# Keys as three bf16 parts, each neighbour tile gathered once into a ring, and norms and finish over pieces of seven blocks

**Trace summary.** One profiled execution on the slowest core, in us unless ns is written; L12 is line 12 of the kernel. 1 busy time (PEld: TensorE's weight loads), 2 busy tenths in 40 slices (PEclk: granted clock), 3 DMA queues, 4 the chain that ended last, 5 costly groups with the idle time before them and its releaser, 6 DMA issues. The chain is left out here.

```text
span 7604.8 us, 193645 instructions
## 1 busy us (share of the span) xinstructions
PE 5816.0 (76%) x46725; PEld 4891.0 (64%) x46725; DVE 4953.3 (65%) x19172; ACT 3888.9 (51%) x16071; POOL 4756.8 (63%) x5032
## 2 busy tenths in 40 slices
PE   1589999999999958999999999991455555555554
PEld 0278888888888827888888888881333333333332
DVE  3877878777877777787878787776333333333334
ACT  0368888888888835888888888883000000000002
POOL 0077676666676606777667677660677777777771
PEclk9999999999999979999999999995555555555556
DMA  5354444444444435444444444443211111111113
GB/s 127 97 156 150 146 146 149 149 147 145 149 149 148 131 114 155 150 147 146 149 149 148 145 150 149 148 146 102 78 53 53 53 53 53 53 53 53 53 53 110
DMA packets 650004, 895.06 MB, mean 118 GB/s; under 512 B 319407, under 2 KB 448343, under 8 KB 649943
## 3 DMA queue, kind: packets, MB, share of 16 engines
q0 software_dynamic: 214032, 548.99, 24.2%
q1 hardware_dynamic: 435911, 345.37, 15.4%
HBM read 824.77 MB, written 68.91 MB: 118 GB/s over the span
## 5 line engine op out<-in xcount | busy, mean ns | idle before, releaser
L930 POOL DMA_INDIRECT a_got<-source_tab,a_index x3328 | 3159.3, 949 | 1333.6 <-issue 947.6
L968 PE MATMUL a_z_ps<-rel_tabs,a_hot 128*128 128x256 bf16 x16640 | 2372.6, 273 | 58.5 <-DVE a_hot L1082 41.0
L1327 PE MATMUL s_sum_ps<-s_got,s_sel 128*128 128x129 f32 x3328 | 1148.8, 478 | 1117.6 <-DVE s_sel L1343 911.9
L1309 POOL DMA_INDIRECT s_got<-h_tab,s_index x1664 | 1579.2, 949 | 509.1 <-issue 495.6
L1327 PEld LDWEIGHTS s_sum_ps<-s_got,s_sel 128*128 128x128 f32 x3328 | 800.3, 318 | 1466.2 <-DVE acc L1353 705.5
L968 PEld LDWEIGHTS a_z_ps<-rel_tabs,a_hot 128*128 128x128 bf16 x16640 | 1457.4, 98 | 244.3 <-issue 70.1
L1353 DVE TENSOR_TENSOR acc<-acc,s_sum_ps 128x129 f32 x1664 | 482.3, 290 | 1324.4 <-PE s_sum_ps L1327 1205.4
L1102 DVE SCALAR_TENSOR_TENSOR acc<-acc,a_shrink,a_sum_ps 128x129 f32 x3328 | 1148.2, 345 | 182.8 <-PE a_sum_ps L951 22.5
L1110 DVE SCALAR_TENSOR_TENSOR a_unread<-a_z_ps,a_bend 128x128 bf16<-128x128 f32 x3328 | 813.4, 284 | 578.8 <-PE a_z_ps L977 574.6
L1057 ACT ACTIVATE a_unread<-a_z_ps 128x128 bf16<-128x128 f32 x3328 | 871.1, 267 | 581.5 <-PE a_z_ps L977 551.7
L1419 ACT ACTIVATE f_x_now<-acc 128x128 f32<-128x128 f32 x1 | 0.3, 309 | 2178.1 <-DVE acc L1444 2178.1
(11 more groups left out here) (195 smaller groups left out, 4244.3 us busy)
## 6 DMA issues: line engine op xcount, KB each, us to landing
a_row_sb<-row_tab SPq DMA_DIRECT2D x418, 512.0 KB
a_got<-source_tab,a_index POOLq DMA_INDIRECT x3328
s_got<-h_tab,s_index POOLq DMA_INDIRECT x1664, 2.5
source_tab<-n_out SPq DMA_DIRECT2D x196, 128.0 KB, 1.7
own_tab<-n_out SPq DMA_DIRECT2D x196, 64.0 KB, 1.5
m_own<-own_tab SPq DMA_DIRECT2D x28, 448.0 KB, 3.6
a_gate<-gate_tab SPq DMA_DIRECT2D x416, 8.0 KB
skip_tab<-l_other SPq DMA_DIRECT2D x1, 6272.0 KB, 23.6
```

The source lines that it names most:

```text
L930: pool.indirect_dma_start(got[:, g, j, :, :].rearrange("p f d -> p (f d)"), None, C.source_tab, bass.IndirectOffsetOnAxis(ap=index[:, par, ...
L968: pe.matmul(z_ps[g % 2][:, j, :], hot[:, g // 2, pack, g % 2 * GROUP + j, :], C.rel_tabs[:, n, :, :].rearrange("p f d -> p (f d)"), start= ...
L1309: pool.indirect_dma_start(got[:, g, j, 0:D], None, C.h_tab, bass.IndirectOffsetOnAxis(ap=index[:, par, n:n + 1], axis=0)).then_inc(got_in[ ...
L1327: mm = pe.matmul(sum_ps[j // 2][:, j % 2, 0:AW], sel[:, g % 2, j, :], got[:, g, j, :], start=True, stop=True)
```

**Starting point.**

| what | before |
|---|---|
| median time (3 runs) | 7610.72 us (7609.56 to 7613.16) |
| the profiled execution's time | 7606.68 us |
| span of the profile | 7604.8 us |
| mean granted TensorE clock | 0.834 |
| busy, TensorE / VectorE / ScalarE / GpSimd | 76% / 65% / 51% / 63% |
| attention, two layers, roughly | 400 to 2650 us and 2880 to 5165 us |
| neighbour sums, roughly | 5354 to 7441 us |

**Reference program.**

```python
h = relu(layernorm(x))
for l in range(2):                                   # attention layers
    xj, xi = h[src], h[dst]
    z = leaky_relu(concat([xj, rf, xi]) @ A1_w[l] + A1_b[l], 0.2)
    alpha = segment_softmax(z @ A2_w[l] + A2_b[l], dst, n)
    msg = (alpha * gate)[:, None] * ((xj @ Wv_w[l] + Wv_b[l]) * rf)
    h = relu(segment_sum(msg, dst, n) + h @ W0_w[l] + W0_b[l])
x = x + h
h = relu(layernorm(x))
mean = segment_sum(h[src], dst, n) / maximum(degree, 1)
return x + relu((h + mean) @ W + b)
```

**Modification.** Five things are changed together.

- `node_tables` splits the key into three bf16 parts (high, middle, low) on ScalarE and GpSimd, and stores them with the value: 320 float32 words for each node in place of 256. There are eight output slots in place of four.
- `attention` adds the key by three bf16 products with a bf16 identity over two steps at once, in place of one float32 product for each step.
- `neighbour_sums` gathers each edge tile once, in tile order, into a ring of 128 slots; the steps read their tile from its slot, whose place TensorE loads into a register. ScalarE waits for the gathers and counts them. VectorE makes selectors one group ahead. `plan_steps` makes a table of tile indices and the slot numbers.
- `layer_norm` becomes `norm_rows`, a pipeline over pieces of seven blocks. In the last norm the second layer's `combine` is part of it, and the skip rows stay in SBUF.
- `finish` becomes a pipeline over pieces of seven blocks: VectorE scales, GpSimd adds, TensorE turns and projects four blocks at a time with the bias as a product, and the output is stored piece by piece.

```diff
+KEY_W = SPLITS * D // 2
+SRC_W = KEY_W + D
+SLOTS = 8
+RING = 128
+SPREAD = BLOCKS - 1
...
 # plan_steps
+            dve.tensor_copy(tile_f[:, :, :], edges[:, :, 0, :]).then_inc(tiles_cast, 1)
+            for c in range(CHUNKS):
+                dve.wait_ge(tile_turned, c + 1)
+                if c >= 2:
+                    dve.wait_ge(tile_stored[c % 2], 16 * (c // 2))
+                dve.tensor_copy(tile_col[:, c % 2, :], tile_ps[c % 2][:, :]).then_inc(tile_copied, 1)
...
 # norm_rows
+            def measure(r):
+                dve.wait_ge(rows_in[r], 32 if r == rounds - 1 else 16)
+                if last:
                     dve.wait_ge(added, r + 1)
+                    s = skip[:, chunk(r), :]
+                    dve.scalar_tensor_tensor(out=s, in0=acc[:, chunk(r), 0:D], scalar=0.0, in1=s, op0=ALU.max,
+                                             op1=ALU.add).then_inc(joined, 1)
+                    dve.wait_ge(joined, r + 1)
+                for b in range(r * per, (r + 1) * per):
+                    dve.bn_stats(stats[:, b, :], skip[:, b, :]).then_inc(counted, 1)
...
+            for n, (r0, r1) in enumerate(spans):
+                for r in range(r0, r1):
+                    measure(r)
+                    if last and r + 2 < rounds:
+                        scale(r + 2)
+                    if n and r == r0:
+                        factors(n - 1)
+                variance(n)
+            factors(len(spans) - 1)
...
 # node_tables
+            def split_key(pair, at):
+                pool.wait_ge(key_high, pair + 1)
+                waits(pool, key_low, pair)
+                pool.tensor_tensor(key_rest[:, :, :], out[:, at:at + 2, KEY], key_part(at, 0), ALU.subtract
+                                   ).then_inc(key_left, 1)
+                pool.wait_ge(key_middle, pair + 1)
+                pool.tensor_tensor(key_part(at, 2), key_rest[:, :, :], key_part(at, 1), ALU.subtract
+                                   ).then_inc(key_low, 1)
...
 # attention
-        got = K.sb("got", [P, GPB, GROUP, 2, D])
+        got = K.sb("got", [P, GPB, GROUP, SRC_W])
...
-                        for j in range(GROUP):
+                        for j in range(0, GROUP, 2):
                             pe.wait_ge(got_in[g * GROUP + j], k * 16 + 16)
-                            last_mm = pe.matmul(z_ps[g % 2][:, j, 0:D], C.ident[:, :], got[:, g, j, 0, :],
-                                                start=False, stop=True, skip_group_check=True)
+                            pe.wait_ge(got_in[g * GROUP + j + 1], k * 16 + 16)
+                            for s in range(SPLITS):
+                                last_mm = pe.matmul(z_ps[g % 2][:, j:j + 2, 0:D], C.ident_b[:, :],
+                                                    got[:, g, j:j + 2, s * D // 2:(s + 1) * D // 2].bitcast(BF16),
+                                                    start=False, stop=s == SPLITS - 1, skip_group_check=True)
...
 # neighbour_sums, GpSimd
+            def emit(k, i):
+                pool.wait_ge(index_in[i % 2], (k - i % 2) * 8 + 16)
                 for g in range(GPB):
+                    waits(pool, landed, k * BATCH + (g * GROUP + GROUP - BATCH))
+                    wait_alone(pool, pair_summed, k * (BATCH // 2) + (g * GROUP + GROUP + SPREAD + 1 - RING) // 2, passed)
                     for j in range(GROUP):
                         n = g * GROUP + j
                         pool.indirect_dma_start(
+                            got[:, i * BATCH + n, 0:D], None, C.h_tab,
+                            bass.IndirectOffsetOnAxis(ap=index[:, i % 2, n:n + 1], axis=0)).then_inc(got_in[n], 16)
...
 # neighbour_sums, TensorE
+                wait_alone(pe, tabs_in[par], k0 * 16 + 32, passed)
                 for g in range(GPB):
+                    slot = fetch_values(pe, blk[:, par, 1, :], g * GROUP, 0, (RING - 1) * AW)
+                    last = g * GROUP + GROUP - 1
+                    need = pe.value_load(blk[0:1, par, 2, last:last + 1], min_val=1, max_val=EDGE_TILES)
+                    wait_alone(pe, sel_ready, k * GPB + (g + 1), passed)
+                    wait_alone(pe, landed, need, passed)
                     for j in range(GROUP):
                         n = g * GROUP + j
-                        pe.wait_ge(got_in[n], k * 16 + 16)
                         if j % 2 == 0:
                             waits(pe, step_added, k * BATCH + (n - 2))
+                        mm = pe.matmul(sum_ps[j // 2][:, j % 2, 0:AW], sel[:, g % 2, j, :],
+                                       ring[:, bass.ds(slot[j], AW)], start=True, stop=True)
...
 # finish, GpSimd
+            for r in range(rounds):
+                pool.wait_ge(scaled, r + 1)
+                pool.wait_ge(h_in[r % 4], 16 * (r // 4 + 1))
+                a = acc[:, chunk(r), 0:D]
+                pool.tensor_tensor(a, a, h[:, r % 4, :, :], ALU.add).then_inc(mixed, 1)
...
 # finish, TensorE
+            for u, (r, b, count) in enumerate(groups):
+                if u + 1 < len(groups):
+                    turn(u + 1)
+                if u >= 2:
+                    pe.wait_ge(finished, u - 1)
+                pe.matmul(out_ps[u % 2][:, 0:count, :].rearrange("p a d -> p (a d)"), C.ones[0:1, :],
+                          bias[0:1, 0:count, :].rearrange("p a d -> p (a d)"), start=True, stop=False,
+                          skip_group_check=True)
+                pe.wait_ge(copied, u + 1)
+                for j in range(count):
+                    mm = pe.matmul(out_ps[u % 2][:, j, :], xt[:, u % 2, j, :], w[:, :], start=False, stop=True,
+                                   skip_group_check=True)
+                mm.then_inc(projected, 1)
...
 # gnn
-                combine(nc, C, layer)
-        layer_norm(nc, C, "l1_", x, True)
+                if layer + 1 < LAYERS:
+                    combine(nc, C, layer)
+        C.skip = K.sb("skip", [P, BLOCKS, D])
+        norm_rows(nc, C, "l1_", x, True)
```

More of the change, by code:

```diff
@@ L198, in plan_steps @@
         first_ps = [K.ps(f"first_ps{i}", [P, P]) for i in range(2)]
+        tile_ps = [K.ps(f"tile_ps{i}", [P, P]) for i in range(2)]
         padded = K.sem("padded")
@@ L221, in plan_steps @@
         last_ready = K.sem("last_ready")
+        tiles_cast = K.sem("tiles_cast")
+        tile_turned = K.sem("tile_turned")
+        tile_copied = K.sem("tile_copied")
+        tile_stored = [K.sem(f"tile_stored{i}") for i in range(2)]
         block = K.block()
@@ L306, in _ @@
                       start=True, stop=True).then_inc(turned, 1)
+            pe.wait_ge(tiles_cast, 1)
+            for c in range(CHUNKS):
+                if c >= 2:
+                    pe.wait_ge(tile_copied, c - 1)
+                pe.transpose(tile_ps[c % 2][:, :], tile_f[:, c, :], C.ident[:, :]).then_inc(tile_turned, 1)
             pe.wait_ge(facts_ready, 2)
@@ L428, in _, with norm_rows @@
             dve.tensor_scalar(ag[:, 1, :], goes, -NEG, NEG, ALU.mult, ALU.add).then_inc(last_ready, 1)
[L431 to L438, removed]
+def norm_rows(nc, C, tag, x, last):
     with ExitStack() as st:
         K = Kit(nc, st, tag)
+        per = 7
+        rounds = BLOCKS // per
+        spans = [(r, min(r + 4, rounds)) for r in range(0, rounds, 4)]
         stats = K.sb("stats", [P, BLOCKS, 6])
-        mv = K.sb("mv", [P, BLOCKS, 2])
+        total = K.sb("total", [P, BLOCKS])
+        apart = K.sb("apart", [P, BLOCKS])
+        spread = K.sb("spread", [P, BLOCKS])
         dev = K.sb("dev", [P, BLOCKS])
         rstd = K.sb("rstd", [P, BLOCKS])
-        other = K.sb("other", [P, BLOCKS if skip else 1, D])
-        loaded = K.sem("loaded")
-        ready = K.sem("ready")
+        shift = K.sb("shift", [P, BLOCKS])
+        inv = K.sb("inv", [P, BLOCKS])
+        own = K.sb("own", [P, 4, per if last else 1, D])
+        skip = C.skip if last else K.sb("rows", [P, BLOCKS, D])
+        rows_in = [K.sem(f"rows_in{r}") for r in range(rounds)]
+        own_in = [K.sem(f"own_in{i}") for i in range(4)]
+        cleared = K.sem("cleared")
+        inverted = K.sem("inverted")
+        scaled = K.sem("scaled")
         added = K.sem("added")
+        joined = K.sem("joined")
         counted = K.sem("counted")
-        aggregated = K.sem("aggregated")
+        link = K.sem("link")
         shifted = K.sem("shifted")
         rooted = K.sem("rooted")
-        inverted = K.sem("inverted")
-        centred = K.sem("centred")
-        scaled = K.sem("scaled")
+        ready = K.sem("ready")
         clipped = K.sem("clipped")
@@ L461, in layer_norm, with chunk @@
         block = K.block()
+        own_v = C.own_tab.rearrange("(r i p) d -> r p i d", p=P, i=per)
+        h_v = C.h_tab.rearrange("(r i p) d -> r p i d", p=P, i=per)
+        def chunk(r):
+            return slice(r * per, (r + 1) * per)
         @block.gpsimd
         def _(pool):
[L465 to L468, removed]
+            pool.memset(skip[:, FULL_BLOCKS, :], 0.0).then_inc(cleared, 1)
+            if not last:
```

(220 more changed lines are left out.)

247 lines of the change are left out of this document (129 added, 118 removed).

**After the run.** Change in run time: -4.2%.

The kernel after takes 7289.16 us (median of 4 runs, 7282.56 to 7291.9), that of before in the same comparison 7611.94 us: the ratio is 0.9575, with a 95% interval from 0.9558 to 0.9591. The time lies inside the range (7020 to 7300 us), near its upper end; the gain is 323 us where 460 were forecast.

A forecast was written before the change was run, and what follows sets the result against it. It took TensorE to bound attention and GpSimd's gather pace the neighbour stage; -180 (attention) - 115 (neighbour stage) - 95 - 65 - 45 (pipelines) + 40 (costs) = -460 us gave 7150 us, range 7020 to 7300 us.

The forecast's parts named there:

- the tile table in the plan: Plan stage: the added tile table was counted as a cost of 10 us.
- TensorE bounds attention, and fewer key products shorten it: Attention: TensorE busy 95.7%; key products fall from 0.278 to 0.214 us a step, 212 us in all, 180 us counted.
- the discount: Attention: of 212 us saved on key products, 180 us counted as realised, because VectorE and ScalarE stand at 80%.
- GpSimd can issue a gather in less time (1.25 us) than TensorE needs for a step (1.29 us), so the gathers do not become attention's bound: Attention: GpSimd's own pace, 1.25 us a gather in the neighbour stage, stays below the shortened step of 1.29 us.
- Larger rows do not slow a gather: Attention: rows grow from 1024 to 1280 bytes; 949 ns a gather held for 512 and 1024 bytes alike.
- That attention would be bound by gathers at 1.56 us each, and the kernel end near 8030 us: Attention, the strongest opposing case: gather pace grows with row size, 700 us longer; chance of a slower kernel overall 0.05.
- The neighbour stage falls by 96 gathers at 1.25 us, 115 us: Neighbour stage: bound by GpSimd's pace; 1664 gathers become 1568, saving 120 us, counted as 115 us.
- Combine with the last norm, first norm, finish: 95, 45 and 65 us: Between attention and neighbour gathers, first norm, and after the last gather: pipelining saves 95, 45 and 65 us.
- The key's split costs 30 us in the node tables: Node tables: splitting the key was counted as a cost of 30 us for both layers.

**Why the prediction was right in direction and some 40% too large.**

The kernel got 323 us faster, by four main contributions: the split key 109 us (measured by undoing it alone, its costs in the node tables included), the fused combine and last norm 85 us, the pipelined finish 52 us, and one neighbour gather for each tile 50 us (the last three from the stretches of the traces). The first norm's pipeline, less the tile table in the plan, gave 26 us: with the keys undone the first attention gather comes at 367.3 us, before the change at 393.8. Finish's share is known to some 10 us only: in the four other kernels that have it unchanged, the last stretch took 116 to 123 us, where it was 113 in the kernel after.

The gain fell 137 us short of the forecast 460. Attention makes up 50 of that and the neighbour stage 65. No term of the gain came out larger than forecast, so the time lies inside the range of 7020 to 7300 us by the range's width, near its upper end.

Point by point:

- *TensorE bounds attention, and fewer key products shorten it.* Right, with its size off. The products fell by more than the forecast 212 us, 923.9 to 682.4 us, but 130 us of gain came where 180 were counted. The step that failed is the discount: that VectorE and ScalarE, at 80% busy, would take back only some 30 of the 212 us. Once in each batch of 16 steps TensorE waits for the first scaled messages: VectorE makes their weights behind four additions, ScalarE scales, and only then can TensorE sum. In steady attention (500 to 2500 us) that wait was 72 of TensorE's 80 idle us before, and 100 of 108 after, though a batch took less time. Over both layers it grew from 182 to 237 us, and the sums themselves from 914 to 935 us; some 36 us of the products' gain remain unassigned. With these weights made ahead of the additions and nothing else changed, the wait fell to 55 us and the kernel took 7238.62 us.
- *GpSimd can issue a gather in less time (1.25 us) than TensorE needs for a step (1.29 us), so the gathers do not become attention's bound.* Right: with one gather in four left out, attention did not move (7289.05 us). But the margin was thin. With the weights made ahead of the additions, the gathers became the bound after some 20 us a layer, at 1.299 us each. The 1.25 us did not hold there: 733 of 3328 gathers took more than 1.0 us (67 before the change, 468 after it), and most of these ended about 0.82 us after one of VectorE's bf16 one-hot comparisons.
- *Larger rows do not slow a gather.* As forecast: half of the gathers took 0.946 us or less with rows of 1280 bytes as with 1024. The mean rose from 949 to 966 ns with the gathers longer than 1.0 us, of which 449 of 468 ended about 0.82 us after one of VectorE's bf16 one-hot comparisons or after a small subtraction of two SBUF operands. That attention would be bound by gathers at 1.56 us each, and the kernel end near 8030 us, did not come about.
- *The neighbour stage falls by 96 gathers at 1.25 us, 115 us.* This step failed: 50 us came. GpSimd did set the pace, but 1.25 us was not its own alone. A gather that starts while VectorE compares two operands in SBUF to make a selector is held until that instruction ends. Before, a selector was tied to the landing of the gathers, and 356 of 416 started 0.3 to 0.5 us after one had begun; between 5500 and 6500 us 25 of 798 gathers were longer than 1.0 us. With the ring and the selectors made ahead, which were not undone one by one, selectors start at any point of a gather's round: 112 of 769 gathers were longer than 1.0 us, and the mean over the stage rose from 949 to 994 ns, 0.045 us on 1568 gathers, 71 us. With the selectors' row of numbers in PSUM and nothing else changed, the mean was 943 ns, the stage 1955.8 us and the kernel 7212.43 us, which is 77 us less and slightly more than the whole miss of this term, as the holds that the kernel before had are gone too. The Trainium skill, on the page "SBUF — State Buffer" in the section "SBUF: two separate sides", says that VectorE and GpSimd share a port pair under an exclusive lock, held for a whole instruction, and that a VectorE instruction with two SBUF inputs takes part in it against a GpSimd instruction that reads SBUF; the gather's indices lie there. By that rule the move to PSUM should free the gathers, and the traces agree: 125 gathers of that stretch started inside a selector there as well, and none was longer than 1.0 us. By the same rule a selector that starts inside a gather should wait for it, and there the traces differ: 223 did so in the kernel after, and none took more than 0.72 us.
- *Combine with the last norm, first norm, finish: 95, 45 and 65 us.* 85 us came in the stretch of combine and last norm, 52 in the last stretch. The first norm's 45 less 10 for the tile table came out as 26. The finish was counted without a look at what would bound it: TensorE does, since its chain is nearly unbroken there, with 38.8 us spent on the bias as a product, and it runs at about half clock (0.53 between 7180 and 7240 us), as in the stage before, where the clock was 0.50 with TensorE 42% busy.
- *The key's split costs 30 us in the node tables.* It cost 29 us.

**What to carry to other kernels.**

When an engine's queue sets a stage's pace, its time per item holds only for the way the other engines' instructions fall against it; ask whether a change that decouples them moves VectorE's two-operand SBUF work, or bf16 comparisons as here, onto the starts of GpSimd's gathers, and put one of two operands into PSUM where it can be. When work is taken from the busiest engine of a software pipeline, look for its one wait per round before crediting the saving: the wait can grow as the work shrinks (here from 182 to 237 us), and reordering the instructions ahead of it can cost nothing. Behind it ask for the next bound, which here was only 20 us a layer away.

**What the runs showed of the hardware.**

- A gather of 128 rows by GpSimd took 0.94 us alone; with r us left of a VectorE comparison of two SBUF operands at its start it took r + 0.82 us (up to 1.47 us), and with one of the operands in PSUM none of 1568 took more than 0.97 us. Such a comparison that started inside a gather was not held: in the neighbour stage before, 415 did so and none took more than 0.69 us.
- VectorE's bf16 one-hot comparisons, of one tensor in SBUF with one number for each partition, went with the same hold in attention: in the kernel after, of 255 gathers that started with more than 0.2 us of one left, 245 took more than 1.0 us, and they ended about 0.82 us after it. No run changes these comparisons alone.
- VectorE's additions into SBUF with the other operand in PSUM (290 ns) never held a gather: in the neighbour stage after, 379 gathers started inside one and outside any selector, and the longest took 0.96 us.
- TensorE at clock 0.50 in the neighbour stage stayed near it into finish (0.53 between 7180 and 7240 us) and came to 0.93 between 7245 and 7280 us; eight projection records took 2.01 us at 7223 us and 1.09 us at 7265 us.
